# Layer 0 attention: probabilities turned as halves of 64 rows, both groups in one two-bank tile

## The chip, the cores and the metric

The kernel runs as one launch on the 8 cores of one Trainium2 chip. The metric is device time of the slowest core, in microseconds. Three runs of the kernel before took 398.96, 400.28 and 427.25 us, median 400.28.

## The reference

Two transformer layers on x of shape (4, 512, 128). Each is `x + gate * attention(h)` and then `x + gate * ffn(h)`, where h is a layer norm of x, scaled and shifted. The change lies in the attention of layer 0 ("path attention"), 32 heads of width 8, cut to what matters:

```
Mw     = where(strict, wh @ wh.T * beta, 0)            # wh: normalised directions, per head
Bmat   = solve_triangular(Mw + I, where(strict, wh @ kh.T * beta, 0))
logits = (qh @ kh.T - where(incl, qh @ wh.T, 0) @ Bmat) * SCALE
p      = softmax(where(incl, logits, -1e30))           # causal, 512 x 512 per head
o      = p @ vh                                        # per head, then @ o_w.T
```

Layer 1 has plain attention with 16 heads of 64; both feed-forward parts quantise their operands in blocks of 16.

## The kernel before, in words

Two cores share one of the four batches. Both run the whole layer 0 attention of their batch; the other parts of the program (the start, the sweep that builds keys and directions, the output projection, both feed-forwards, layer 1) are not touched by the change.

`path_attention` (L704) works on the 32 heads as two groups (`NG` = 2) of 16 heads, and on the 512 tokens as 64 chunks (`NCH`) of `C` = 8 tokens. For one chunk i and one group r the 128 partitions are 16 heads times 8 query tokens, and the free axis is the tokens that the chunk may see, 8(i+1) of them, which fill `tiles(i)` = 1, 2, 3 or 4 column tiles of 128. The 128 pairs (r, i) are taken in the order chunk by chunk, both groups of a chunk next to one another (`order`). `BCH` = 4 chunks make a block.

Five engines work on it, each with its own list of instructions, tied by semaphores:

- TensorE, `scores` (L829): for a chunk, the product that carries z on (L842) and the scores (L850), each as two products of 64 rows and 64 columns. Every fp32 product is two instructions.
- VectorE, `largest` (L938): copies the chunk's own 8 logits into the scores' bank (L946) and takes the negated maximum (L948).
- ScalarE, `keep_moved` (L907) copies z back from PSUM (L914); L926 takes the exponential of the scores, giving the probabilities `prob`, and their sum.
- TensorE, `turn` (L854): transposes the probabilities tile by tile, 128 x 128, against the identity (L860), into bank `ps_t[n % 2]`: the first group uses one bank, the second group the other.
- VectorE, `copy_turned` (L775): copies such a bank to `probT[r][kb % 2]` in SBUF (L783), one copy for each chunk and group.
- TensorE, `values` (L864): once all four chunks of a block are copied, probabilities times values for the block (L877), once per group.
- GpSimd builds the block-diagonal operands of the coming block (L533) and sums the outputs of finished blocks.

The loops of TensorE and VectorE go over pairs, that is over both groups of a chunk. For pair p, TensorE issues the scores of chunk p, then, where a block came ready, `values` of both groups, then the turn of chunk p - 1 (`LT` = 2 positions behind). VectorE does `largest` for both groups of chunk p, then `copy_turned` for both groups of chunk p - 1. Values of block kb stand in the pair of chunk 4 kb + 5. In some of the first 36 pairs VectorE also does steps that round the weights of the feed-forward (`split_round`). The turn of position n waits for the exponential of n and for the copy of n - 2, which is the same bank.

After the last chunk, TensorE turns chunk 63 in pair 64 and does the last values in pair 65. Then `spread_sums` multiplies the reciprocals of the sums into the layout of the output, `stay_awake(.., 2)` (L1025) issues two products of 128 x 512 whose result nobody reads, and VectorE extracts the last outputs and divides.

Both `probT` and `prob` are allocated in `program` (L1470) and kept over two stages; the sweep ahead of the path attention uses `probT` as scratch space.

Of the kernel before, what the change touches and what calls it, by code (L numbers as in the profile page):

```python
# [21 lines left out]
P = 128  # L22
# [5 lines left out]
TT = T // P  # L28
# [6 lines left out]
HALF = P // 2  # L35
HH8 = HG // 2
NG = H0 // HG
# [666 lines left out]
def path_attention(nc, keep):  # L704
# [6 lines left out]
    with ExitStack() as ctx:  # L711
# [14 lines left out]
        ps_t = [m.ps(f"t{r}", [P, 512]) for r in range(2)]  # L726
# [4 lines left out]
        t_copied = [m.sem(f"t_copied{r}") for r in range(2)]  # L731
# [43 lines left out]
        def copy_turned(vec, n):  # L775
            r, i = order[n]
            kb = i // BCH
            vec.wait_ge(t_done, n + 1)
            if kb >= 2:

                vec.wait_ge(pv_done, v_blocks.index((r, kb - 2)) + 1)
            j = tiles(i)
            nc.vector.tensor_copy(probT[r][kb % 2][:, 0:j, i % BCH, :], ps_t[n % 2][:, 0:j * P].rearrange("p (j f) -> p j f", f=P))\  # L783
                .then_inc(t_copied[n % 2], 1)

        with nc.Block() as block:
# [41 lines left out]
            def _(pe):  # L828
# [25 lines left out]
                def turn(n):  # L854
                    pe.wait_ge(exp_done, n + 1)
                    if n >= 2:
                        pe.wait_ge(t_copied[n % 2], n // 2)
                    r, i = order[n]
                    for j in range(tiles(i)):
                        ins = nc.tensor.transpose(ps_t[n % 2][:, j * P:(j + 1) * P], prob[r][i % BCH][:, j * P:(j + 1) * P],  # L860
                                                  keep["ident"][:])
                    ins.then_inc(t_done, 1)

                def values(r, kb):  # L864
                    for i in range(kb * BCH, (kb + 1) * BCH):
                        pe.wait_ge(t_copied[pos[r, i] % 2], pos[r, i] // 2 + 1)
# [23 lines left out]
                for pair in range(0, END, NG):  # L890
# [4 lines left out]
                    for n in both:  # L895
                        if n in values_at:
                            values(*values_at[n])
                    for n in both:
                        if LT <= n < S + LT:
                            turn(n - LT)  # L900
# [5 lines left out]
            def _(act):  # L906
# [9 lines left out]
                for n in range(S):  # L916
# [6 lines left out]
                    if i >= BCH:  # L923

                        act.wait_ge(t_done, pos[r, i - BCH] + 1)
                    nc.scalar.activation(prob[r][i % BCH][:, 0:size(i)], ps_s[n % 3][:, 0:size(i)], ACT.Exp,  # L926
                                         bias=nmax[:, col:col + 1], accum_out=rsum[:, col:col + 1]).then_inc(exp_done, 1)
                    if extract_at.get(n, LAST_OWN) < LAST_OWN:
# [5 lines left out]
                        nc.scalar.copy(own_raw[:].rearrange("p c h i -> p (c h i)"), ps_o[:]).then_inc(own_copied, 1)  # L934

# [534 lines left out]
def program(nc, a, out):  # L1470

    with ExitStack() as ctx:
# [9 lines left out]
        with ExitStack() as path:  # L1482
            m = Names(nc, path, "keep")
            keep["probT"] = [[m.sb(f"probT{r}{k}", [P, TT, BCH, P]) for k in range(2)] for r in range(NG)]
# [82 lines left out]
```

## Time and profile before

| what | us |
|---|---|
| profiled execution, whole | 400.4 |
| span of its slowest core (core 5) | 398.6 |
| spans of the eight cores | 395.4 to 398.6 |
| TensorE products busy | 344.2 (86%) |
| VectorE busy | 318.2 (80%) |
| ScalarE busy | 194.5 (49%) |
| GpSimd busy | 181.3 (45%) |
| L860 transposes, 320 | 52.9 |
| L783 copies of turned probabilities, 128 | 56.5 |

The stage of the path attention lasts on core 5 from about 106.5 to 258 us. "Busy" of TensorE counts overlapping pipelined instructions once, and the end of each is modelled, so a busy TensorE need not be at its peak. The mean granted TensorE clock over the span, as a share of full speed, was 0.949 on core 5 and between 0.957 and 0.978 on the others. Full speed is 2.4 GHz, the other level is half of it.

### The profile page before, as it was taken

The page shows a single profiled execution, that of the slowest core. Times are in us where ns is not written, and L with a number is a line of the kernel's source. Part 1 is how long each engine was busy: PE and PEld are TensorE (multiplying, and loading weights), DVE is VectorE, ACT ScalarE, POOL GpSimd, SP SyncE. Part 2 cuts the span into 40 slices and gives each one's busy share as a digit, 9 for nine tenths or more (in the row PEclk, how much of TensorE's full clock was granted, in tenths as well). Part 3 has the DMA queues.
Part 4 walks back from the last instruction along what each step waited for, and adds up shares of the span by engine and source line. Part 5 has one row for each costly group of instructions (what it writes and reads, how often), then busy time and mean ns, then how long its engine had stood idle before and what let it go on. Part 6 is the DMA issues. An engine that isn't in the chain of part 4 may idle for free. (4 is left out here: it accounts for less than half of the span.)

```text
span 398.6 us, 8262 instructions; the slowest of 8 cores (395.4 to 398.6 us)
## 1 busy us (share of the span) xinstructions
PE 344.2 (86%) x2986; PEld 192.1 (48%) x2986; DVE 318.2 (80%) x750; ACT 194.5 (49%) x566; POOL 181.3 (45%) x213
## 2 busy tenths in 40 slices
PE   2695886778999899999999999887989979999886
PEld 1232443443666566655555555543544434446533
DVE  3887499999887988988888878969967577776594
ACT  1277100104377668878888676322112367766311
POOL 7993266664579969685344355110011544400000
PEclk9899589999955899999999999999999999999999
DMA  7940000000000000000000000000000000000000
GB/s 187 262 158 0 3 0 0 0 0 2 1 2 3 1 4 2 2 2 2 2 3 2 2 2 2 2 2 0 0 0 2 0 0 2 2 1 2 2 0 13
DMA packets 3754, 6.69 MB, mean 17 GB/s; under 512 B 1611, under 2 KB 2635, under 8 KB 3499
## 3 DMA queue, kind: packets, MB, share of 16 engines
q1 hardware_dynamic: 3603, 5.92, 5.0%
q8 instruction: 24, 0.39, 0.4%
q0 software_dynamic: 112, 0.26, 0.4%
q14 instruction: 15, 0.12, 0.1%
HBM read 6.05 MB, written 0.13 MB: 15 GB/s over the span
## 5 line engine op out<-in xcount | busy, mean ns | idle before, releaser
L850 PE MATMUL path_s<-keep_z,path_bdq 64*64 64x32 f32 (+59 forms) x480 | 75.0, 430 | 2.1 <-ACT keep_prob L926 2.1
L842 PE MATMUL path_z<-keep_z,path_bdh 64*64 64x32 f32 (+58 forms) x472 | 70.2, 423 | 0.0
L783 DVE COPY keep_probT<-path_t 128x128 f32<-128x128 f32 (+3 forms) x128 | 56.5, 483 | 14.7 <-PE path_t L860 14.7
L926 ACT ACTIVATE keep_prob<-path_s,path_nmax 128x8 f32<-128x8 f32 (+42 forms) x128 | 61.2, 481 | 11.7 <-DVE path_nmax L948 9.8
L948 DVE TENSOR_REDUCE path_nmax<-path_s 128x1 f32<-128x8 f32 (+42 forms) x128 | 54.9, 429 | 4.4
L914 ACT COPY keep_z<-path_z 128x8 f32<-128x8 f32 (+61 forms) x124 | 44.0, 371 | 23.1 <-PE path_z L842 20.6
L860 PE MATMUL path_t<-keep_ident,keep_prob 128*128 128x128 f32 x320 | 52.9, 298 | 0.7 <-DVE keep_probT L783 0.7
L860 PEld LDWEIGHTS path_t<-keep_ident,keep_prob 128*128 128x128 f32 x320 | 35.4, 147 | 24.3 <-issue 13.7
L664 PE MATMUL sweep_v<-keep_probT,keep_same 128*128 128x512 f32 (+7 forms) x64 | 28.9, 580 | 13.6 <-DVE keep_probT L579 13.6
L842 PEld LDWEIGHTS path_z<-keep_z,path_bdh 64*64 64x64 f32 x472 | 29.5, 151 | 22.7 <-issue 15.4
L533 POOL TENSOR_TENSOR path_bdh<-keep_seen,keep_same 128x256 f32<-128x256 f32 x30 | 25.7, 856 | 28.6 <-PE path_s L850 28.3
L850 PEld LDWEIGHTS path_s<-keep_z,path_bdq 64*64 64x64 f32 x480 | 29.1, 150 | 4.3 <-ACT keep_prob L926 3.0
L1376 ACT ACTIVATE att_prob<-att_s,att_nmax 128x512 f32<-128x512 f32 x32 | 21.8, 687 | 14.8 <-DVE att_nmax L1424 14.8
L613 ACT ACTIVATE keep_lg<-sweep_l,sweep_masked 128x64 f32<-128x64 f32 x16 | 4.7, 376 | 48.6 <-PE sweep_l L681 48.6
L642 POOL TENSOR_TENSOR sweep_kprod<-keep_moved,keep_w 128x64 f32<-128x64 f32 (+6 forms) x14 | 18.7, 1336 | 16.7 <-DVE keep_moved L601 16.6
L533 POOL TENSOR_TENSOR path_bdq<-keep_seen,keep_same 128x256 f32<-128x256 f32 x30 | 26.1, 871 | 0.0
L926 ACT ACTIVATION_READ_ACCUMULATOR keep_prob<-path_s,path_nmax 128x1 f32 x128 | 25.4, 198 | 0.0
L877 PE MATMUL path_o<-keep_probT,keep_v 128*32 128x128 f32 (+3 forms) x640 | 24.5, 287 | 0.3 <-DVE keep_probT L783 0.3
L946 DVE COPY path_s<-keep_lg 128x8 f32<-128x8 f32 x128 | 20.6, 161 | 3.8 <-PE path_s L850 2.0
L1424 DVE TENSOR_REDUCE att_nmax<-att_s 128x2 f32<-128x1024 f32 x16 | 19.6, 1223 | 4.0 <-PE att_s L1272 4.0
L664 PEld LDWEIGHTS sweep_v<-keep_probT,keep_same 128*128 128x128 f32 x64 | 11.4, 215 | 22.8 <-DVE keep_probT L579 17.4
L1029 PE MATMUL ffn_psx<-keep_wqkvT,keep_ident 128*128 128x512 f32 x46 | 21.1, 593 | 0.0
(265 smaller groups left out, 655.1 us busy)
## 6 DMA issues: line engine op xcount, KB each, us to landing
keep_wqkvT<-in_wqkvT SPq DMA_DIRECT2D x1, 1536.0 KB
keep_wg<-in_wg SPq DMA_DIRECT2D x1, 704.0 KB
start_qkvb<-in_qkvb SPq DMA_DIRECT2D x1, 512.0 KB, 5.0
keep_b_v<-in_b_v SPq DMA_DIRECT2D x1, 512.0 KB
keep_woT<-in_woT SPq DMA_DIRECT2D x1, 512.0 KB
start_wmod<-in_wmod SPq DMA_DIRECT2D x2, 192.0 KB, 5.5
start_wmod<-in_wmod SPq DMA_DIRECT2D x1, 384.0 KB, 6.2
keep_wd<-in_wd SPq DMA_DIRECT2D x1, 352.0 KB
```

What stands on the lines that cost most here:

```text
L533: return eng.tensor_tensor(dst[:].rearrange("p c (h d) -> p c h d", d=HD), src[:, :, k * BCH:(k + 1) * BCH].rearrange("p d c -> p c d").un ...
L664: ins = nc.tensor.matmul(ps_v[g][:, lo:c0 + BANK, :].rearrange("p c n -> p (c n)"), keep["same"][:], prod[g][:, lo:c0 + BANK, :].rearrange ...
L783: nc.vector.tensor_copy(probT[r][kb % 2][:, 0:j, i % BCH, :], ps_t[n % 2][:, 0:j * P].rearrange("p (j f) -> p j f", f=P))\
L842: ins = nc.tensor.matmul(ps_z[n % 2][rows, 0:C * i], block_h(r, i // BCH)[rows, i % BCH, :], now[rows, :], start=True, stop=True)
L850: ins = nc.tensor.matmul(ps_s[n % 3][rows, 0:C * i], block_q(r, i // BCH)[heads, i % BCH, :], now[heads, :], start=True, stop=True)
L860: ins = nc.tensor.transpose(ps_t[n % 2][:, j * P:(j + 1) * P], prob[r][i % BCH][:, j * P:(j + 1) * P], keep["ident"][:])
L877: ins = nc.tensor.matmul(ps_o[q0:q0 + QH * HD, (r * OCH + at) * QH * C:(r * OCH + at + BCH) * QH * C] .rearrange("p (c f) -> p c f", c=BCH ...
L914: nc.scalar.copy(z[r][(i + 1) % 2][:, 0:C * i], ps_z[n % 2][:, 0:C * i]).then_inc(z_copied, 1)
L926: nc.scalar.activation(prob[r][i % BCH][:, 0:size(i)], ps_s[n % 3][:, 0:size(i)], ACT.Exp, bias=nmax[:, col:col + 1], accum_out=rsum[:, co ...
L948: nc.vector.tensor_reduce(nmax[:, col:col + 1], ps_s[n % 3][:, 0:size(i)], AX_X, ALU.max, negate=True).then_inc(max_done, 1)
L1029: nc.tensor.matmul(bank[:], keep["ident"][:], keep["wqkvT"][:, 0, 0:512], start=True, stop=True)
L1376: nc.scalar.activation(prob[n % 2][k][:], ps_s[n % 2][:, k, :], ACT.Exp, bias=nmax[:, n, k:k + 1], accum_out=rsum[:, n, k:k + 1]).then_inc ...
```

## The change

Four things are done in `path_attention`, and one in the allocation.

The bank pair `ps_t[0]`, `ps_t[1]` becomes one tile `ps_t` of two banks. Bank a no longer belongs to a group but to a half of the partitions: each 128 x 128 transpose becomes two, of rows 0 to 63 into bank 0 and of rows 64 to 127 into bank 1. Both groups of a chunk lie side by side in each bank, group r at column (r * 4 + j) * 64 for tile j. `t_done` counts chunks, not positions: it is raised once, after both groups are turned.

`copy_turned` acts once for a chunk, on the first group's turn. It waits for `t_done` and copies bank 0 and bank 1, each for both groups, into `probT_both`. The turn of a chunk waits, at its first group, for both copies of the chunk before; `values` waits once, for all copies of its block. ScalarE waits for `t_done` of chunk i - 4 before it writes `prob` again.

For the last chunk VectorE copies bank 0 alone; bank 1 is copied by ScalarE, after its last exponential.

In the pair after the last chunk, `stay_awake` issues two products ahead of the last turn, into a bank of scores that is free.

`probT` becomes one tile for both groups for each of its two buffers, and the old names are views of it.

```diff
-        ps_t = [m.ps(f"t{r}", [P, 512]) for r in range(2)]
+        ps_t = m.ps("t", [P, 2, 512])
-        t_copied = [m.sem(f"t_copied{r}") for r in range(2)]
+        t_copied = m.sem("t_copied")
@@ copy_turned
-            vec.wait_ge(t_done, n + 1)
-            if kb >= 2:
-
-                vec.wait_ge(pv_done, v_blocks.index((r, kb - 2)) + 1)
-            j = tiles(i)
-            nc.vector.tensor_copy(probT[r][kb % 2][:, 0:j, i % BCH, :], ps_t[n % 2][:, 0:j * P].rearrange("p (j f) -> p j f", f=P))\
-                .then_inc(t_copied[n % 2], 1)
+            if r == 0:
+                vec.wait_ge(t_done, i + 1)
+                if kb >= 2:
+
+                    vec.wait_ge(pv_done, v_blocks.index((NG - 1, kb - 2)) + 1)
+                turned = ps_t[:].rearrange("p a (r j f) -> p a r j f", r=NG, f=HALF)
+                for a in range(2 if i < NCH - 1 else 1):
+                    nc.vector.tensor_copy(keep["probT_both"][kb % 2][:, :, 0:tiles(i), i % BCH, a * HALF:(a + 1) * HALF],
+                                          turned[:, a, :, 0:tiles(i), :]).then_inc(t_copied, 1)
@@ turn
+                    r, i = order[n]
                     pe.wait_ge(exp_done, n + 1)
-                    if n >= 2:
-                        pe.wait_ge(t_copied[n % 2], n // 2)
-                    r, i = order[n]
+                    if i and r == 0:
+                        pe.wait_ge(t_copied, 2 * i)
                     for j in range(tiles(i)):
-                        ins = nc.tensor.transpose(ps_t[n % 2][:, j * P:(j + 1) * P], prob[r][i % BCH][:, j * P:(j + 1) * P],
-                                                  keep["ident"][:])
-                    ins.then_inc(t_done, 1)
+                        for a in range(2):
+                            rows = slice(a * HALF, (a + 1) * HALF)
+                            at = (r * TT + j) * HALF
+                            ins = nc.tensor.transpose(ps_t[:, a, at:at + HALF], prob[r][i % BCH][rows, j * P:(j + 1) * P],
+                                                      keep["ident"][rows, rows])
+                    if r == NG - 1:
+                        ins.then_inc(t_done, 1)
@@ values
-                    for i in range(kb * BCH, (kb + 1) * BCH):
-                        pe.wait_ge(t_copied[pos[r, i] % 2], pos[r, i] // 2 + 1)
+                    pe.wait_ge(t_copied, 2 * (kb + 1) * BCH)
@@ TensorE's loop, between values and turn
+                    if pair == S:
+                        stay_awake(nc, keep, ps_s[S % 3], 2)
@@ ScalarE
-                        act.wait_ge(t_done, pos[r, i - BCH] + 1)
+                        act.wait_ge(t_done, i - BCH + 1)
@@ ScalarE, after its loop
+                act.wait_ge(t_done, NCH)
+                act.wait_ge(pv_done, NG * (NCH // BCH - 2))
+                nc.scalar.copy(keep["probT_both"][(NCH // BCH - 1) % 2][:, :, :, BCH - 1, HALF:P],
+                               ps_t[:].rearrange("p a (r j f) -> p a r j f", r=NG, f=HALF)[:, 1]).then_inc(t_copied, 1)
@@ program
-            keep["probT"] = [[m.sb(f"probT{r}{k}", [P, TT, BCH, P]) for k in range(2)] for r in range(NG)]
+            keep["probT_both"] = [m.sb(f"probT{k}", [P, NG, TT, BCH, P]) for k in range(2)]
+            keep["probT"] = [[keep["probT_both"][k][:, r] for k in range(2)] for r in range(NG)]
```

## Rows read from the trace of the kernel before

**Rows 1.** Busy time in four stretches (us busy, instructions, PEclk = granted clock), core 5.
```profile
107.00:131.00 24.00, 23.57 (x324) 15.32 (x324) 18.70 (x99) 18.10 (x97) 20.88 (x24) 0.57 0.01 3
131.00:167.00 36.00, 33.93 (x484) 21.25 (x484) 32.55 (x114) 27.40 (x108) 28.70 (x33) 0.95 0.01 2
167.00:208.00 41.00, 41.00 (x552) 24.05 (x550) 34.98 (x98) 33.89 (x101) 21.70 (x26) 1.00 0.01 3
208.00:256.00 48.00, 47.06 (x580) 26.02 (x582) 40.92 (x89) 32.42 (x83) 19.54 (x24) 1.00 0.01 2
```

The columns of rows 1 are: the stretch, its length, then busy time and instructions of TensorE's products, its weight loads, VectorE, ScalarE and GpSimd, then the granted clock, the DMA share and GB/s.

**Rows 2.** Waits in the stage, 107 to 256 us (total us, times, longest).
```profile
DVE keep_probT L783 <- PE path_t L860: 14.7, 14, 2.0
```

**Rows 3.** Timeline of TensorE, chunks 54 to 57 (start, us, instruction).
```profile
219.70 1.09 PE L860 MATMUL path_t<-keep_ident,keep_prob 128*128 128x128 f32 x8
...
221.14 0.53 PE L842 MATMUL path_z<-keep_z,path_bdh 64*64 64x432 f32 x2
221.15 0.53 PE L850 MATMUL path_s<-keep_z,path_bdq 64*64 64x432 f32 x2
221.50 0.53 PE L842 MATMUL path_z<-keep_z,path_bdh 64*64 64x432 f32 x2
...
228.71 0.60 PE L842 MATMUL path_z<-keep_z,path_bdh 64*64 64x456 f32 x2
...
230.40 2.36 PE L877 MATMUL path_o<-keep_probT,keep_v 128*32 128x128 f32 x64
```

**Rows 4.** Timeline of VectorE, the same chunks.
```profile
220.39 1.29 DVE L783 COPY keep_probT<-path_t 128x512 f32<-128x512 f32 x2 [1.90 <-PE path_t L860]
...
225.90 1.28 DVE L783 COPY keep_probT<-path_t 128x512 f32<-128x512 f32 x2
...
228.60 1.28 DVE L783 COPY keep_probT<-path_t 128x512 f32<-128x512 f32 x2
...
233.38 1.29 DVE L783 COPY keep_probT<-path_t 128x512 f32<-128x512 f32 x2 [1.97 <-PE path_t L860]
```

**Rows 5.** Timeline, transposes of weights in the feed-forward behind the stage.
```profile
264.87 0.80 PE L1099 MATMUL ffn_psm<-keep_ident,keep_wg 88*128 88x88 f32 x8 [0.30 <-PEq L1002]
```

**Rows 6.** Groups by form, 90 to 280 us (busy us, mean ns, idle before).
```profile
L783 DVE COPY keep_probT<-path_t 128x512 f32<-128x512 f32 x32 | 20.5, 683 | 6.7 <-PE path_t L860 6.7
...
L934 ACT COPY path_own_raw<-path_o 128x512 f32<-128x512 f32 x7 | 4.1, 584 | 0.7 <-PE path_o L877 0.5
...
L1029 PE MATMUL path_s<-keep_wqkvT,keep_ident 128*128 128x512 f32 x4 | 1.9, 592 | 0.0
```

**Rows 7.** Timelines of VectorE and TensorE, a block with three tiles.
```profile
187.32 1.02 DVE L783 COPY keep_probT<-path_t 128x384 f32<-128x384 f32 x2 [1.20 <-PE path_t L860]
...
189.69 1.01 DVE L783 COPY keep_probT<-path_t 128x384 f32<-128x384 f32 x2
...
191.89 1.01 DVE L783 COPY keep_probT<-path_t 128x384 f32<-128x384 f32 x2
...
197.31 1.02 DVE L783 COPY keep_probT<-path_t 128x384 f32<-128x384 f32 x2 [0.90 <-PE path_t L860]
...
193.91 0.52 PE L842 MATMUL path_z<-keep_z,path_bdh 64*64 64x360 f32 x2
...
196.73 0.87 PE L860 MATMUL path_t<-keep_ident,keep_prob 128*128 128x128 f32 x6
```

**Rows 8.** Timeline of VectorE, a pair with one tile at the low clock.
```profile
121.90 0.17 DVE L946 COPY path_s<-keep_lg 128x8 f32<-128x8 f32 x1 [0.18 <-PE path_s L850]
```

**Rows 9.** Timeline, the last turn and the last values.
```profile
253.17 1.23 PE L860 MATMUL path_t<-keep_ident,keep_prob 128*128 128x128 f32 x8 [0.66 <-DVE keep_probT L783]
...
254.67 1.96 PE L877 MATMUL path_o<-keep_probT,keep_v 128*32 128x128 f32 x64 [0.28 <-DVE keep_probT L783]
```

**Rows 10.** The same 20 us on core 0 and on core 5 (columns as rows 1).
```profile
110.00:130.00 20.00, 17.57 (x312) 11.48 (x309) 16.06 (x84) 13.89 (x79) 18.51 (x21) 1.00 0.01 3
...
110.00:130.00 20.00, 20.00 (x268) 12.65 (x268) 15.56 (x79) 14.87 (x76) 16.96 (x19) 0.51 0.01 2
```

## The prediction

> **What bounds the kernel now.** The change touches only the path attention of layer 0, so I first cut the span into that stage's four quarters by busy time per engine [rows 1]. A chunk's probabilities fill one, two, three or four column tiles of 128, and the quarters are those counts. TensorE is busy almost throughout, VectorE is next: it stands idle 5.3, 3.4, 6.0 and 7.1 us of them, 21.8 us in all, and 14.7 us of that is one wait, the copy of turned probabilities for the turn itself [rows 2]. That says that turning faster can pay, and that VectorE's own work caps what it pays.
>
> Then the order of time inside one block of four pairs of chunks, with four tiles a chunk. On TensorE a pair is scores (S), the turn of the pair before (T), and at every fourth pair the values (V) between them. T is eight transposes in 1.09 us, from 219.70; S starts at 228.71 and runs to 230.40, V another 2.30 us behind it [rows 3]. VectorE starts the two copies of a pair at 220.39 behind 1.90 us of waiting, runs without a gap at 2.70 us a pair (225.90 to 228.60), and starts copies again at 233.38 behind 1.97 us of waiting [rows 4]. So both engines are full in three pairs of four, and only the pair with the values, where T stands behind V, leaves VectorE idle. A block takes 12.99 us.
>
> **What the change does to T.** Each 128x128 transpose becomes two of 64 rows. A half has the same 128 stationary columns but 64 moving ones. Three rows bear on the price. The transposes now run at (1.09 - 0.27) / 7 = 0.117 us each, including one wait between the groups. Eight transposes with 128 stationary and 88 moving columns run at (0.80 - 0.24) / 7 = 0.080 us (0.24 being about the last one's pipeline time) [rows 5]: the pace follows the moving columns, and loading 128 stationary columns takes no longer than 0.08 us. Four products on separate quarters of the array, two of z and two of the scores, start together, and the next four 0.36 us later, which is one product's streaming time [rows 3]; so instructions on different rows of the array do overlap when they write different banks, and the two halves write different banks (`ps_t[:, a]`). The pair of halves is therefore bounded below by 64 columns, 0.053 us (half of 0.107), and above by two halves one after the other, each held by its load, 0.12 to 0.16 us. I take 0.06 us, because the nearest rows overlap fully. With four tiles T is then 7 x 0.06 = 0.42 us between first and last start instead of 0.82, and 0.45 us less with the shorter last one; with three, two and one tiles 0.35, 0.25 and 0.17 us less (0.2 where the clock is low). The 320 transposes (sixteen chunks each of one, two, three and four tiles, two groups) become 640 instructions.
>
> The Trainium skill's page "TensorE: Matmul & The Clock Gate", section "LDWEIGHTS (loading the stationary operand)", says that a load costs its columns over 1.2 GHz whatever its rows: an estimate of 107 ns for a half here, so that by the page T would shrink by nothing.
>
> **What VectorE keeps.** Copies stay at two a pair. Each now takes 64 rows of both groups, 2 x tiles x 64 columns, as many as before: 683 ns with four tiles [rows 6]. The shorter runs of 64 I price at 0 (bounds: 0, and 0.05 us a copy, an allowance: the reduce and copy rows show a time that goes by columns alone). The total falls by one copy, the very last. Two waits get tighter. The copies start only when both groups are turned; that costs nothing in three pairs of four, where VectorE is still in its reductions, and is in the term below for the fourth. And T waits for both copies of the pair before, not for one bank. Queued behind it on TensorE are the next scores, and for these VectorE waits.
>
> **The sum.** One block with four tiles, from the start of copies behind V (time 0), with both tighter waits: two pairs of VectorE, 2 x 2.70 = 5.40; the third pair's copies, 1.28, to 6.68; T may start at 6.8 and gives TensorE to S at 7.4; S 1.69, to 9.1; V 2.30, to 11.4; T and the signal to VectorE 0.78 (0.42 + 0.27 + 0.08), to 12.15. That is 0.85 less than 12.99. VectorE's own four pairs take 10.8, so it still waits, but only 1.3 us. Three such blocks and the piece before the last turn give 2.75 us. With three tiles: 2 x 2.20 + 1.01 + 0.1 + 0.46 for T, then S and V 2.82, then 0.65 = 9.45 against 9.99 [rows 7]: 0.55 a block, four blocks 2.15 us. With two tiles VectorE's pace swallows the middle and only the T behind V is shorter: 0.25 and 0.2 a block, 0.85 us. With one tile VectorE waits for scores 0.18 us a pair [rows 8] and some more at a values pair; I give 0.12 us a pair, 1.9 us for sixteen. Sum 7.65 us.
>
> The end. The last turn now stands behind two extra 128x512 products, four instructions at (1.9 - 0.59) / 3 = 0.43 us each [rows 6], 1.75 us in all. They start about 0.6 us behind the start of T(62), the turn of chunks 62, and end at 2.35. T(63) waits anyway for VectorE's last reductions and copies, 1.45 + 1.28 us behind the copies that released T(62), so to about 2.75: the busy products are hidden with 0.4 us to spare, and without that cover would cost their 1.75. T(63) before started at 253.17, behind 0.66 us of wait for one copy [rows 9]; it now waits for both, 0.2 us later in VectorE's chain. From its start to the last values it took 1.50 (254.67); now T 0.77 and one copy, VectorE's of the first bank beside ScalarE's of the second (584 ns for 512 columns [rows 6]), 0.68, as long. Together 0.2 us later. Semaphore instructions: three waits fewer ahead of V and one fewer a pair, under V and S; 0.
>
> 7.65 - 0.2 = 7.4 us off. The profiled execution took 400.4 us (span 398.6 and 1.8 around it); the median of the runs is 400.28. So 393.0 us, 1.8% less. Bounds by the same rows: at most VectorE's 21.8 us of idle, at least nothing.
>
> **Rivals.**
> 1. *T doesn't shrink.* Either the halves' loads hold them, as the page's rule has it, or the two row groups take turns. At 0.107 us a pair of halves the time is 400.5; at 0.12, T is 0.1 us longer with four tiles and every wait for both copies shows, 0.2 us a block over 16 blocks and 0.5 us at the end: 404. Against it: the 0.080 us of rows 5 and the overlap of rows 3. For it: no row shows a transpose on part of the array's rows. Chance 0.15.
> 2. *VectorE catches up.* If the copies and turns interleave better than my chain, TensorE's saving of 16 x (0.45 + 0.35 + 0.25 + 0.2) = 20 us shows for more than a third of it. Against it: VectorE has no gap in three of four pairs. About 14 us: 386. Chance 0.09.
> 3. *The clock (the other side).* On this core the first quarter ran at a granted clock of 0.57 of full speed; in the same 20 us a core at 1.00 got through 312 matmuls and this one through 268 [rows 10], so 20 us at the low level cost 2.8 us there, 0.14 a us; where TensorE is the bound the price goes to 0.5 a us. It is the stretch of the shortest products. The change shortens T by half just there and leaves pauses where VectorE sets the pace. If the low level then lasts from the first quarter into the second and third, 24 us more at 0.3 a us cancel the gain; beyond that the kernel is slower: 401 to 409, middle 404. The Trainium skill (the same page, "Part 4: PE-mode transpose") holds that transposes do not count as TensorE activity for the clock: by that the shorter T would not matter to it. Against the rival: from 167 us on the clock was 1.00 with TensorE at 100% [rows 1], and 10% less of it leaves it nine tenths full. Chance 0.10.
>
> **Chances.** My chain 0.66 (389.5 to 397: the upper end if 0.05 us a copy or a late T eats half; the lower if VectorE's first pair of each block loses its small gap too). Rivals 0.15, 0.09, 0.10. About 2% is what a measurement of this kernel can tell from no change: below 392.3 lies a third of my chain (0.23) and rival 2, 0.32; above 408.3 a bit of rival 3, 0.03; between, 0.65. For 8 in 10 the range takes in my chain (0.65), the upper half of rival 2 (0.04), the lower halves of rivals 1 and 3 (0.11): 388.5 to 401.5.
>
> **What would show it.** Right: transposes 640 strong, halves starting in twos, 0.42 to 0.5 us between a four-tile T's first and last start; VectorE's wait for T falls from 14.7 us to about 8; 2.7 us a pair without V unchanged; a four-tile block of 12.1 to 12.2 us. Wrong: the two halves start 0.05 us or more apart, copies longer than 0.72 us with four tiles, a low granted clock beyond 145 us, or T(63) starting more than 3 us behind T(62).

## The result

The changed kernel took 398.44 us (median of 20 runs) against 399.99 us for the kernel before in the same series: a ratio of 0.9962, 95% interval 0.995 to 0.9974. It is faster by 1.5 us, a fifth of the 7.4 us that were forecast, and the time lies inside the stated range.

The stage is measured here on each core from VectorE's first copy of own logits to the first product of the output projection. Its median over the eight cores fell from 152.40 to 150.22 us. What follows the stage took 137.8 us on some cores and 139.1 on others, before and after alike: where it took 139.1, the granted clock was at its low level for 3.4 us somewhere between 373 and 380 us. That was so on two cores of eight in the profile before and on four in the profile after, and it can move the time of the slowest core by as much as the change does. In some executions one die is slower in later parts of the program, so the experiments are read by stages and blocks, not by spans.

The busy rows of the changed kernel and its two groups around the turn, from its page (engine, busy us, share, instructions; then line, engine, operation, count, busy us, mean ns, idle before):

```profile
PE 337.0 (85%) x3310; PEld 187.6 (47%) x3310; DVE 315.1 (79%) x749; ACT 194.0 (49%) x567; POOL 181.7 (46%) x213
...
L785 DVE COPY keep_probT<-path_t 128x128 f32<-128x128 f32 (+3 forms) x127 | 55.8, 480 | 14.8 <-PE path_t L865 14.6
...
L865 PE MATMUL path_t<-keep_ident,keep_prob 64*128 64x64 f32 x640 | 35.4, 238 | 5.3 <-DVE keep_probT L785 3.7 <-ACT keep_prob L933 0.3
```

The transposes fell from 52.9 us of busy time to 35.4. VectorE's copies cost what they did (480 ns in the mean, 483 before), and VectorE waits for the turn as long as before: 14.6 us against 14.7 [rows 2]. The four stretches of rows 1 after the change (slowest core, same columns):

```profile
107.00:131.00 24.00, 22.62 (x366) 16.15 (x364) 18.96 (x100) 17.61 (x98) 21.04 (x24) 0.60 0.01 3
131.00:167.00 36.00, 33.43 (x572) 20.64 (x568) 31.66 (x115) 27.74 (x111) 29.68 (x34) 0.98 0.01 3
167.00:208.00 41.00, 38.97 (x660) 21.90 (x660) 35.46 (x99) 33.16 (x101) 22.32 (x27) 1.00 0.01 3
208.00:256.00 48.00, 44.99 (x713) 23.90 (x706) 41.17 (x90) 33.37 (x84) 20.48 (x25) 1.00 0.01 2
```

TensorE, full in the third stretch and nearly so in the fourth before [rows 1], now has idle time there. VectorE's busy time rose by 0.5 us at most in any of them. What TensorE saved was turned into waiting. The waits of the stage say for what (107 to 256 us; total, times, longest):

```profile
PEld path_t L865 <- ACT keep_prob L933: 22.0, 42, 1.0
...
DVE keep_probT L785 <- PE path_t L865: 14.6, 14, 1.7
...
PEld path_o L882 <- DVE keep_probT L785: 8.6, 14, 1.0
...
PE path_t L865 <- DVE keep_probT L785: 3.7, 16, 0.3
```

The same waits in the kernel before (core 5):

```profile
PEld path_o L877 <- DVE keep_probT L783: 3.0, 7, 0.6
...
PE path_t L860 <- DVE keep_probT L783: 0.7, 1, 0.7
```

The values (`path_o`) now wait for VectorE's copies in 14 places, 8.6 us, where it was 3.0 us before, and the turn waits for them in 16, where it did so once.

A table by blocks shows where the 2.2 us came from. A block runs from the start of the copies of chunk i to those of chunk i + 4; the numbers are medians over the eight cores. From chunk 20 on the cores agree to 0.15 us, other than in `relief_after` (up to 1.2) and in two blocks of `split2` (up to 0.7). In the first five blocks they differ by up to 2.2 us, with where the low clock fell on each, so these medians are less firm. The kernels below the second row are the experiments.

```
copies of chunk      0     4     8    12    16    20    24    28    32    36    40    44    48    52    56  stage
tiles                1     1     1     1     2     2     2     2     3     3     3     3     4     4     4
before            5.26  6.45  6.77  6.76  8.31  8.36  7.37  8.35 10.00  9.97 10.00 10.53 12.55 12.99 13.01  152.4
after             5.22  6.15  6.73  6.55  8.50  8.32  7.32  8.85 10.21  9.95  9.75 10.07 12.17 12.38 12.18  150.2
full              5.71  6.55  6.77  6.60  9.55  8.69  7.51  8.48 10.36 10.23 10.06 10.64 12.61 12.99 13.01  156.7
relief_before     5.16  6.37  6.77  6.53  7.13  7.34  6.98  7.54  9.66  9.97 10.00 10.53 12.55 12.99 13.01  148.0
relief_after      5.25  6.09  6.62  6.99  8.62  7.22  6.63  7.75  9.45  9.02  8.90  9.45 11.09 11.47 11.50  141.6
nr_before         5.28  6.43  6.01  7.28  8.30  8.36  7.37  7.77  9.55  9.97 10.00 10.53 12.55 12.99 13.01  151.3
nr_after          5.23  6.15  6.73  6.99  9.64  8.33  7.32  7.64  9.75  9.95  9.75 10.07 12.18 12.38 12.18  150.1
turnfirst         4.79  5.53  6.32  8.38  7.31  8.22  8.21  8.42  9.66  9.90 10.16 10.01 11.18 12.28 12.56  149.9
splitonly         4.80  6.29  6.37  9.00  7.88  8.07  7.45  8.03  9.20  9.54  9.65  9.88 11.39 11.99 12.10  148.3
split             4.79  5.72  6.37  9.57  7.20  7.44  7.84  7.93  8.76  9.51  9.80  9.83 10.90 11.90 12.22  146.8
split2            4.79  5.72  6.38  7.15  8.22  7.15  7.08  8.28  8.68  9.25  9.80  9.83 10.90 11.90 12.22  144.4
```

By tiles the change gave -0.6, +0.6, -0.5 and -1.8 us, where the forecast had -1.9, -0.85, -2.15 and some -2.7. From chunk 20 on, where the medians are firm, it gave -1.9 us in all. In the two blocks of chunks 28 and 32 it lost 0.7 us.

One block with four tiles, in time. TensorE and VectorE of the changed kernel (start, us, instruction, idle before):

```profile
218.44 0.71 PE L865 MATMUL path_t<-keep_ident,keep_prob 64*128 64x64 f32 x16
219.20 1.29 DVE L785 COPY keep_probT<-path_t 128x512 f32<-128x512 f32 x2 [1.67 <-PE path_t L865]
...
224.52 1.28 DVE L785 COPY keep_probT<-path_t 128x512 f32<-128x512 f32 x2
225.94 0.71 PE L865 MATMUL path_t<-keep_ident,keep_prob 64*128 64x64 f32 x16 [0.29 <-DVE keep_probT L785]
...
227.20 1.28 DVE L785 COPY keep_probT<-path_t 128x512 f32<-128x512 f32 x2
228.53 2.36 PE L882 MATMUL path_o<-keep_probT,keep_v 128*32 128x128 f32 x64 [0.18 <-DVE keep_probT L785]
...
230.82 0.71 PE L865 MATMUL path_t<-keep_ident,keep_prob 64*128 64x64 f32 x16
...
231.57 0.69 DVE L785 COPY keep_probT<-path_t 128x512 f32<-128x512 f32 x1 [1.60 <-PE path_t L865]
```

The reader is to see three things. The turn is 0.71 us long, not 1.09 [rows 3]. VectorE's copies run at 2.67 us a pair without a gap. And the values start at 228.53, 0.05 us behind the end of the fourth pair's copies (227.20 + 1.28), not when the scores end. So the cycle of this block (chunk 52) is three of VectorE's pairs and its copies (9.28), V (2.29), and the turn until the next copies start (0.75), 12.37 us with the small gaps. TensorE's saving lies in none of these but the last.

In the block of chunk 36, with three tiles, the copies and TensorE's list had ended together before the change already. The timeline of the kernel before:

```profile
183.88 1.01 DVE L783 COPY keep_probT<-path_t 128x384 f32<-128x384 f32 x2
184.88 1.92 PE L877 MATMUL path_o<-keep_probT,keep_v 128*32 128x128 f32 x48
...
186.74 0.87 PE L860 MATMUL path_t<-keep_ident,keep_prob 128*128 128x128 f32 x6
```

and of the kernel after, the same chunks:

```profile
183.66 1.01 DVE L785 COPY keep_probT<-path_t 128x384 f32<-128x384 f32 x2
...
184.72 1.92 PE L882 MATMUL path_o<-keep_probT,keep_v 128*32 128x128 f32 x48
...
186.58 0.59 PE L865 MATMUL path_t<-keep_ident,keep_prob 64*128 64x64 f32 x12
...
187.21 1.02 DVE L785 COPY keep_probT<-path_t 128x384 f32<-128x384 f32 x2 [1.30 <-PE path_t L865]
```

Before, V started at 184.88 as the copies ended at 184.89. It did not wait for them: TensorE has no gap there, and with VectorE relieved (`relief_before` below) this block keeps its 9.97 us. After, V started at 184.72, 0.05 us behind copies that ended at 184.67, and TensorE had idled 0.11 us ahead of it. Counted from the start of the block that is 7.46 us instead of 7.53: the copies let the values start only 0.07 us sooner. From the turn's start to VectorE's copies it was 0.58 us before (187.32 [rows 7] less 186.74) and is 0.63: the shorter turn of both groups takes as long as the first group's half of the long turn. Nothing is left of the gain.

The block of chunk 32 lost 0.2 us in the same two places. Before:

```profile
174.07 1.01 DVE L783 COPY keep_probT<-path_t 128x384 f32<-128x384 f32 x2
...
174.92 1.92 PE L877 MATMUL path_o<-keep_probT,keep_v 128*32 128x128 f32 x48
```

and after:

```profile
173.72 1.01 DVE L785 COPY keep_probT<-path_t 128x384 f32<-128x384 f32 x2
...
174.78 1.92 PE L882 MATMUL path_o<-keep_probT,keep_v 128*32 128x128 f32 x48 [0.16 <-DVE keep_probT L785]
```

Before, V started 0.16 us ahead of the end of the second copy (175.08), as the first group's values need the first copy alone. Now they need both, and V starts 0.05 us behind the end of the second.

### The profile page after: what moved, and what is told of

Same layout as the page of the kernel before. It is cut to its first block and busy times, and to the rows that moved or that the text cites. A ratio compares the mean times of both kernels' runs of the same rounds, so it can differ in the third digit from the quotient of the medians.

```text
span 397.1 us, 8742 instructions; the slowest of 8 cores (393.3 to 397.1 us)
## 1 busy us (share of the span) xinstructions
PE 337.0 (85%) x3310; PEld 187.6 (47%) x3310; DVE 315.1 (79%) x749; ACT 194.0 (49%) x567; POOL 181.7 (46%) x213
## 5 line engine op out<-in xcount | busy, mean ns | idle before, releaser
L852 PE MATMUL path_s<-keep_z,path_bdq 64*64 64x32 f32 (+59 forms) x480 | 76.8, 430 | 1.1 <-ACT keep_prob L933 1.0
L785 DVE COPY keep_probT<-path_t 128x128 f32<-128x128 f32 (+3 forms) x127 | 55.8, 480 | 14.8 <-PE path_t L865 14.6
L921 ACT COPY keep_z<-path_z 128x8 f32<-128x8 f32 (+61 forms) x124 | 41.6, 369 | 12.7 <-PE path_z L844 11.6
L865 PEld LDWEIGHTS path_t<-keep_ident,keep_prob 64*128 64x128 f32 x640 | 27.0, 144 | 30.2 <-ACT keep_prob L933 22.0
L865 PE MATMUL path_t<-keep_ident,keep_prob 64*128 64x64 f32 x640 | 35.4, 238 | 5.3 <-DVE keep_probT L785 3.7
L852 PEld LDWEIGHTS path_s<-keep_z,path_bdq 64*64 64x64 f32 x480 | 27.0, 147 | 7.0 <-ACT keep_prob L933 5.7
L1040 PE MATMUL ffn_psx<-keep_wqkvT,keep_ident 128*128 128x512 f32 x46 | 22.6, 628 | 0.0
L664 PEld LDWEIGHTS sweep_v<-keep_probT,keep_same 128*128 128x128 f32 x64 | 11.4, 215 | 22.7 <-DVE keep_probT L579 17.3
L882 PEld LDWEIGHTS path_o<-keep_probT,keep_v 128*32 128x32 f32 (+3 forms) x640 | 16.0, 112 | 12.6 <-DVE keep_probT L785 8.6
```

The costliest lines, as they stand in the source:

```text
L664: ins = nc.tensor.matmul(ps_v[g][:, lo:c0 + BANK, :].rearrange("p c n -> p (c n)"), keep["same"][:], prod[g][:, lo:c0 + BANK, :].rearrange ...
L785: nc.vector.tensor_copy(keep["probT_both"][kb % 2][:, :, 0:tiles(i), i % BCH, a * HALF:(a + 1) * HALF], turned[:, a, :, 0:tiles(i), :]).th ...
L852: ins = nc.tensor.matmul(ps_s[n % 3][rows, 0:C * i], block_q(r, i // BCH)[heads, i % BCH, :], now[heads, :], start=True, stop=True)
L865: ins = nc.tensor.transpose(ps_t[:, a, at:at + HALF], prob[r][i % BCH][rows, j * P:(j + 1) * P], keep["ident"][rows, rows])
L882: ins = nc.tensor.matmul(ps_o[q0:q0 + QH * HD, (r * OCH + at) * QH * C:(r * OCH + at + BCH) * QH * C] .rearrange("p (c f) -> p c f", c=BCH ...
L921: nc.scalar.copy(z[r][(i + 1) % 2][:, 0:C * i], ps_z[n % 2][:, 0:C * i]).then_inc(z_copied, 1)
```

## The experiments

Theory A: VectorE's pairs and its copies, with the values and the turn waiting for both groups' copies, take what the halves save. Rival B: the halves themselves lose it inside TensorE. Theory D, for the two-tile blocks: a small VectorE step now meets a GpSimd instruction.

**full: the halves undone, the waits kept.**

```diff
-                        for a in range(2):
-                            rows = slice(a * HALF, (a + 1) * HALF)
-                            at = (r * TT + j) * HALF
-                            ins = nc.tensor.transpose(ps_t[:, a, at:at + HALF], prob[r][i % BCH][rows, j * P:(j + 1) * P],
-                                                      keep["ident"][rows, rows])
+                        ins = nc.tensor.transpose(ps_t[:, r, j * P:(j + 1) * P], prob[r][i % BCH][:, j * P:(j + 1) * P],
+                                                  keep["ident"][:])
... and the copies of both engines laid out by groups again
```

> The changed kernel with whole 128x128 transposes again (bank = group), all else of the change kept: one t_done a chunk, copies only after both groups, a turn and the values wait for both copies. Block times are from the start of the copies behind one values to the next. Theory A (the combined waits cost what the halves gain): with four tiles a block stays bound by TensorE, 13.0 to 13.2 us (before 12.99, after 12.2 to 12.4); with three tiles VectorE's three pairs, the values' wait for both groups, V and the full T give 10.2 to 10.3 (before 9.97, after 9.95); the stage of the attention 154 to 155.5 us against 152.4 before and 150.2 after. Rival B (the waits are free, the gain is lost elsewhere): blocks as before, 9.97 and 12.99, stage 152.4.

The stage took 156.7 us, more than the 154 to 155.5 expected; on the cores it was 154.9 to 157.2. With four tiles the blocks are 12.61, 12.99 and 13.01, those of before: TensorE binds them. With three tiles they are 10.36, 10.23, 10.06 and 10.64, by 0.36, 0.26, 0.06 and 0.11 us longer than before. So the combined waits cost 0.8 us there, and 2.2 us in the blocks with fewer tiles, part of which is clock: only 0.6 of these 2.2 lie in the blocks of chunks 20 to 28, where the cores agree. The halves alone, after against full, give 0.15, 0.28, 0.31 and 0.57 us a three-tile block and 0.44, 0.61 and 0.83 with four. Its waits:

```profile
DVE keep_probT L785 <- PE path_t L862: 18.6, 14, 2.2
...
PEld path_o L879 <- DVE keep_probT L785: 6.6, 13, 0.8
```

The waits alone bring VectorE's wait for the turn from 14.7 to 18.6 us, and the halves take it back to 14.6. That is why this wait looked untouched by the change.

The other way round, halves with copies for each group, was not tried: both groups' results share the two banks, so VectorE would read a bank while TensorE still writes the other group's columns into it. The Trainium skill ("PSUM — Partial Sum Buffer", "PSUM bank collisions raise a hardware error") calls this an error that the hardware does not arbitrate; no run here shows it.

**relief_before and relief_after: VectorE relieved in both kernels.**

```diff
-                    nc.vector.tensor_reduce(nmax[:, col:col + 1], ps_s[n % 3][:, 0:size(i)], AX_X, ALU.max,
+                    nc.vector.tensor_reduce(nmax[:, col:col + 1], keep["ident"][:, 0:C], AX_X, ALU.max,
...
-                                         bias=nmax[:, col:col + 1], accum_out=rsum[:, col:col + 1]).then_inc(exp_done, 1)
+                                         bias=nmax[:, col:col + 1], scale=0.001, accum_out=rsum[:, col:col + 1]).then_inc(exp_done, 1)
```

> The kernel before with VectorE relieved: the maximum is taken over 8 columns of a constant instead of up to 512 logits, and the exponential gets a scale of 0.001 so that it stays finite; so the softmax is not computed. The reduce falls from 0.6 to 0.17 us with four tiles. Theory A (before, TensorE bound the four-tile blocks): a four-tile block stays at 12.8 to 13.0 us. Rival C (VectorE bound them already before the change): it falls below 12.3.

> The changed kernel with the same relief of VectorE (maximum over 8 constant columns, scale 0.001; the softmax is not computed). Theory A (VectorE's reductions and copies cap the gain): with VectorE out of the way the shorter T shows in full, a four-tile block of 11.2 to 11.7 us, 1.3 to 1.7 less than the relieved kernel before (without relief the difference is 0.6), and the stage 5 to 8 us shorter than that of the relieved kernel before. Rival B (the gain is lost inside TensorE, by drains or issue around the halves): the difference stays at 0.6 a block and about 2 us for the stage.

These two kernels leave out the softmax's maximum, so they serve for timing alone. The relieved kernel before keeps its four-tile blocks to the hundredth, 12.55, 12.99, 13.01, and the three-tile blocks of chunks 36, 40 and 44 as well, 9.97, 10.00 and 10.53: there TensorE set the pace, not VectorE. In the block of chunk 32 VectorE had a part, as it falls from 10.00 to 9.66, though TensorE was busy without a gap in it [rows 1]. The relieved changed kernel has 11.09, 11.47 and 11.50, by 1.5 us less in each, and the stage is 6.4 us shorter, 141.6 against 148.0. Two of its cores had a granted clock of 0.81 up to 190 us and took 145.6 and 145.8; the other six took 139.6 to 142.4, against 147.3 to 148.1 in the relieved kernel before. Timeline of VectorE, relieved kernel before, then after:

```profile
214.62 1.29 DVE L783 COPY keep_probT<-path_t 128x512 f32<-128x512 f32 x2 [2.45 <-PE path_t L860]
217.26 1.29 DVE L783 COPY keep_probT<-path_t 128x512 f32<-128x512 f32 x2 [0.16 <-PE path_t L860]
...
227.62 1.29 DVE L783 COPY keep_probT<-path_t 128x512 f32<-128x512 f32 x2 [2.45 <-PE path_t L860]
```

```profile
218.91 1.29 DVE L785 COPY keep_probT<-path_t 128x512 f32<-128x512 f32 x2 [2.51 <-PE path_t L865]
221.17 1.29 DVE L785 COPY keep_probT<-path_t 128x512 f32<-128x512 f32 x2 [0.23 <-PE path_t L865]
...
230.39 1.29 DVE L785 COPY keep_probT<-path_t 128x512 f32<-128x512 f32 x2 [2.52 <-PE path_t L865]
```

Both now wait for the turn in every pair, so TensorE paces both, at 2.64 us a pair before and 2.26 after. The halves are worth 6.4 us where VectorE has room, and 2.2 where it has not. Rival B falls: nothing inside TensorE takes the gain. In the blocks of chunks 36 to 44 the halves are worth 0.95 to 1.10 us here, and 0.02 to 0.46 with VectorE's full work.

**nr_before and nr_after: the rounding of the third weight left out.**

```diff
-                            for k in range(3) for d, step in ((0, 0), (1, 1), (2, 2), (3, 3), (7, 5))}
+                            for k in range(2) for d, step in ((0, 0), (1, 1), (2, 2), (3, 3), (7, 5))}
...
-                              for k in range(3) for late, first, end in ((0, 4, 5), (1, 6, 10))}
+                              for k in range(2) for late, first, end in ((0, 4, 5), (1, 6, 10))}
```

> The changed kernel without the rounding steps of the third weight (on VectorE in the pairs of chunks 24 to 35 and their GpSimd steps), so that weight stays unrounded. The block of chunks 28 to 32 took 8.35 us before and 8.85 after; one rounding step in it (L139) took 0.17 us before and 0.70 after. Theory D (that step now meets a GpSimd instruction and waits it out): without the steps the block takes 7.3 to 7.5 us, and the kernel before without them 7.3 to 7.5 as well, so that the loss of 0.5 us is gone. Rival E (the two-tile blocks lose 0.5 us by the combined waits): the changed kernel stays 0.3 to 0.5 us behind the kernel before without them, at 7.8 to 8.

> The kernel before without the rounding steps of the third weight, which stays unrounded; the pair to the changed kernel without them, whose blocks of chunks 28 and 32 took 7.64 and 9.75 us. Theory D (the 0.5 us there was a meeting of one rounding step with a GpSimd instruction): block 28 takes 7.5 to 7.7 us and block 32 9.7 to 10.0, so that the change loses nothing in these two without the steps. Rival E (combined waits): 7.1 to 7.3 in block 28.

The third weight stays unrounded in both. Without the steps the block of chunk 28 takes 7.77 us before and 7.64 after, where 7.3 to 7.7 had been expected; with them 8.35 and 8.85. The loss of 0.5 us is gone. The block of chunk 32 stays 0.20 us longer (9.55, 9.75), so that one is the combined waits, as its timeline above has it. The step in question, with GpSimd beside it, in the timeline of before:

```profile
163.08 0.85 POOL L533 TENSOR_TENSOR path_bdh<-keep_seen,keep_same 128x256 f32<-128x256 f32 x1
163.79 0.17 DVE L139 TENSOR_SCALAR path_inv<-path_inv 128x22 f32<-128x22 f32 x1
163.88 0.86 POOL L533 TENSOR_TENSOR path_bdq<-keep_seen,keep_same 128x256 f32<-128x256 f32 x1
```

and of after:

```profile
162.69 0.88 POOL L533 TENSOR_TENSOR path_bdq<-keep_seen,keep_same 128x256 f32<-128x256 f32 x1
162.89 0.71 DVE L139 TENSOR_SCALAR path_inv<-path_inv 128x22 f32<-128x22 f32 x1
```

Before, it came 0.14 us ahead of the end of one GpSimd instruction (163.93) and took 0.17 us. After, it came 0.2 us behind the start of one, and ended at 163.60, as that one ended at 163.57. It has 22 columns in either case. This step runs three times in the stage on each core, 48 times in the two profiles: it took from 0.17 to 0.83 us, and it always ended 0.03 to 0.04 us behind the GpSimd instruction that was running when it started. The Trainium skill ("SBUF — State Buffer", "Terms") says that VectorE and GpSimd arbitrate for a shared pair of ports, held for a whole instruction while the loser is blocked; these rows agree, 0.71 us against 0.17.

**nobusy and dvelast: the two edits at the end.**

```diff
-                    if pair == S:
-                        stay_awake(nc, keep, ps_s[S % 3], 2)
```

> The changed kernel without the two busy products ahead of the last turn. Theory A (they are hidden behind VectorE's last copies): from the copies of chunk 60 to the last turn 7.01 us as with them, the stage 150.2 us on the cores without a second stretch at the low clock, the granted clock 1.00 to the end of the stage. Rival F (they keep the clock up): a stretch at the low level at the end of the stage, the values from the last turn on 1 us or more longer.

Up to the last turn nothing changed (7.01 us from the copies of chunk 60, as with them), so they are hidden, as the prediction's sum has it. But the stage took 152.7 us, not 150.2. From the last turn to the output projection it was 8.75 us on three cores and 9.01 on four, in place of 7.38; on core 5 it stayed at 7.38. The rest of the 2.5 us is the low-clock stretch at the start of the stage, which was longer on more of the cores here: where it was equal, the stage took 151.5 us against 150.2, and 153.5 against 151.9. The stretch 247 to 258 us on core 0, without them and then with them (columns as rows 1):

```profile
247.00:258.00 11.00, 8.05 (x91) 5.30 (x92) 7.00 (x10) 1.90 (x5) 1.51 (x1) 0.84 0.01 1
```

```profile
247.00:258.00 11.00, 9.89 (x114) 5.14 (x112) 8.82 (x15) 2.62 (x7) 1.51 (x1) 1.00 0.01 2
```

The granted clock, 0.84 of full speed against 1.00, shows a stretch at the 1.2 GHz level. On seven of eight cores the mean over 240 to 260 us was 0.91. Ahead of it TensorE had idled 2.08 us before the last turn. Core 5 had idled 2.09 us and stayed at 1.00, so the idle time alone does not decide it. In no other profile of these kernels did the clock fall there. So the two products save 1.4 to 1.6 us on seven cores, which the prediction never counted: my sum held the clock at 1.00 with or without them.

```diff
-                for a in range(2 if i < NCH - 1 else 1):
+                for a in range(2):
... and the copy at the end of ScalarE's list left out
```

> The changed kernel with the last second bank copied by VectorE, not ScalarE. Theory A (the last values wait for both copies, and the two lie in a row): the last values start 2.1 us behind the last turn in place of 1.50, the reciprocals 0.6 us later, the stage 0.6 us longer, 150.8. Rival: no difference, as the reciprocals bind the end: 150.2.

The last values start 2.09 us behind the last turn, in place of 1.50. The rest of the tail is unchanged, 2.02 and 3.86. The stage went to 152.4, but 1.6 us of that lies in the blocks of chunks 12 and 16 (0.4 and 1.2), where the clock varies from core to core. Cores with equal clock tell the price: where the low stretch at the start of the stage lasted 20.5 us, the stage took 150.7 on two cores here and 150.1 to 150.2 on five of the changed kernel. ScalarE's share of the last copy is worth 0.6 us; it made up for the turn that now waits for both copies.

**turnfirst, splitonly, split, split2: the idle time attacked where the runs had put it.** VectorE waits because the turn stands behind two groups' values. `turnfirst` puts the turn ahead of the values; `splitonly` puts the second group's values one pair later; `split` does both:

```diff
-        values_at = {pos[r, k * BCH + BCH - 1] + LT + NG: (r, k) for r, k in v_blocks}
+        values_at = {pos[r, k * BCH + BCH - 1] + LT + NG + (NG if r and k < NCH // BCH - 1 else 0): (r, k) for r, k in v_blocks}
-        extract_at = {pos[NG - 1, ob * OCH + OCH - 1] + LT + 2: ob for ob in range(NCH // OCH)}
+        extract_at = {pos[NG - 1, ob * OCH + OCH - 1] + LT + 2 + NG * (ob < LAST_OWN): ob for ob in range(NCH // OCH)}
... (below: turnfirst)
-                    for n in both:
-                        if n in values_at:
-                            values(*values_at[n])
                     if pair == S:
                         stay_awake(nc, keep, ps_s[S % 3], 2)
                     for n in both:
                         if LT <= n < S + LT:
                             turn(n - LT)
+                    for n in both:
+                        if n in values_at:
+                            values(*values_at[n])
```

> The changed kernel with a new order on TensorE: the turn goes ahead of the values in every pair, and the second group's values (and ScalarE's copy of the outputs behind them) go one pair later. Theory A (VectorE idles 14.6 us for the turn that stands behind both groups' values): the idle time shrinks to under 6 us, a four-tile block from 12.2 to 12.4 down to 11.0 to 11.8 us, a three-tile block from 9.95 to 9.1 to 9.6, the stage 143 to 147 us. Rival B (the pair is bound by something else, as ScalarE's chain): blocks stay within 0.2 us.

> The changed kernel with the turn ahead of the values in the pair that has both, nothing else moved. Theory A: VectorE's wait for the turn (14.6 us) goes, but the scores of the next pair now stand behind both groups' values, so VectorE waits for scores: a four-tile block 11.9 to 12.2 us against 12.2 to 12.4, the stage 147 to 149.5 us. Rival (order inside the pair is free): 150.2.

> The changed kernel with the second group's values one pair later and the turn left behind the values. Theory A: the turn stands behind one group's values, 1.15 us, in two pairs of four, which VectorE's reductions cover in part: a four-tile block 11.2 to 12.0 us, the stage 146 to 149 us. Rival: 150.2, as TensorE's sum is the same.

> Turn ahead of the values and the second group's values one pair later, on the changed kernel, timed. Its stage took 146.8 us in the first look, 5.6 less than before and 3.4 less than the changed kernel; the rest of the program is the same. Expected 394 to 395.5 us, a ratio to before of 0.986 to 0.989.

`turnfirst` gave a stage of 149.9 us, where 147 to 149.5 had been expected, and so almost nothing: VectorE's wait for the turn went (0.9 us left), and it waits 12.5 us for the scores in its place. `splitonly` gave 148.3, with 10.8 us of waiting for the turn; `split` gave 146.8 and, profiled again, 147.2. The expected 143 to 147 was met at its edge. The waits were to fall under 6 us and were 10.7 (9.6 for the scores, 1.1 for the turn), and the three- and four-tile blocks came down in part only (9.83, 12.22). Timed, `split` took 395.65 us at best (394 to 395.5 expected); no ratio is given for it. In the block of chunk 12 it lost 3 us to a new wait, VectorE's for the first weight's last GpSimd step, 2.2 us. `split2` starts the second and third weight's rounding one pair later:

```diff
-        vector_rounds_at = {NG * (BCH + 3 * BCH * k + d): SPLIT_STEPS * k + step
+        vector_rounds_at = {NG * (BCH + 3 * BCH * k + d + (k > 0)): SPLIT_STEPS * k + step
```

> As the one before, with VectorE's rounding steps of the second and third weight one pair later. In the first look VectorE waited 2.2 us at chunk 15 for GpSimd to finish the first weight (block of chunks 12 to 16 9.57 us in place of 6.6). Expected: that block 7.2 to 7.8 us, the stage 145 us, 392.5 to 394 us, a ratio of 0.981 to 0.985.

It took 393.91 us, the median of six (the kernel before 401.63 in the same series), a ratio to the kernel before of 0.9813 (0.9772 to 0.9854), and the stage 144.4 us, 8.0 less than before and 5.8 less than the changed kernel. Its waits (same view as above):

```profile
DVE path_s L957 <- PE path_s L852: 8.6, 21, 0.7
...
DVE keep_probT L785 <- PE path_t L865: 1.1, 1, 1.1
...
DVE path_amax L133 <- POOL keep_wg L151: 0.2, 1, 0.2
```

VectorE's 14.6 us at the turn became 8.6 us at the scores and 1.1 at the turn. This version beats both kernels. The new order was not tried without the halves, so what it gives alone is not known.

## Why the prediction was wrong

The direction was right and the size wrong by a factor of nearly five: 7.4 us expected, 1.5 measured (2.2 in the stage). The time lies in the range of 388.5 to 401.5, but outside the 389.5 to 397 of the chain itself; what took it in was the room left for rivals 1 and 3, and neither came. By the prediction's own steps:

- **The price of the turn held.** Halves start in twos, 3 to 7 ns apart where the turn follows other work and up to 0.04 us apart where TensorE had waited ahead of it, and in both cases a pair follows the next at 0.063 us (0.06 taken). A four-tile turn is 0.49 us from first to last start, 0.42 expected; its busy time fell by 0.38 us. Rival 1 is out: a pair of halves, each with 128 stationary columns, follows the next at 0.063 us, so no load of 0.107 us stands between them.
- **The step that failed** is, in "The sum", "S 1.69, to 9.1; V 2.30, to 11.4". It lets the values start when TensorE has the scores behind it. They also wait for VectorE's copies of the pair just before, which stand behind three of VectorE's pairs, not two: by the prediction's own figures 3 x 2.70 + 1.28 = 9.4. In the four-tile block of chunk 52 that chain reaches V at 9.33 instead of 9.1, so 12.38 instead of 12.15. With three tiles it is the block of chunk 40 that the sum describes: 7.66 instead of about 7.35, so 9.75 instead of 9.45. TensorE did set the pace of these blocks before, as the prediction has it; what it missed is that VectorE's copies ended only 0.5 us ahead of V in the first of them and 0.16 us in the second, so that they bind as soon as the turns get shorter.
- **One block stood for all.** The 0.85 us of four tiles came from a block of 12.99 and was multiplied; the blocks gave 0.38, 0.61 and 0.83. That the first and the last took 12.17 and 12.18 us, next to the 12.15 of the sum, is chance: the first has shorter logits and was 12.55 before, the last has values of 1.89 us instead of 2.29. The 0.55 us of three tiles gave -0.21, 0.02, 0.25 and 0.46. In the block of chunk 36 the copies let V start only 0.07 us sooner. In that of chunk 32 V waits for both groups' copies where it needed one, 0.2 us. The prediction named the tighter waits, but let them cost nothing beyond its chain, which has no wait of V in it.
- **Two tiles**: 0.85 us of gain expected, 0.6 of loss measured. 0.5 us is the meeting of one rounding step with a GpSimd instruction; that a faster TensorE moves VectorE's small steps against GpSimd's was in no term.
- **One tile**: 1.9 expected, 0.6 measured. `full` loses about 0.4 us against before in these blocks and the halves win 1.0 back. How much of either is clock was not taken apart; that stays open.
- **The end**: 0.2 us later expected at the last turn, 0.24 measured; V followed at 1.50 as said. Missed: the reciprocals, one copy earlier on VectorE, start 1.36 us behind the last turn instead of 1.87, and the projection came 0.28 us forward. So the end was no longer than before (14.39 us from the copies of chunk 60 to the projection, 14.43 before), not 0.2 longer. The busy products cost nothing, as said, but they are not free of effect: without them the clock fell on seven cores.
- **Rival 2** (VectorE catches up, 14 us) did not come: VectorE bound the blocks sooner, not later. Even with VectorE relieved in both kernels the halves are worth 6.4 us (`relief_after`). **Rival 3** (the clock) did not come: the granted clock in the first two stretches was 0.60 and 0.98, 0.57 and 0.95 before [rows 1].
- **The remaining 0.6 us** between stage and time: four cores of eight had 1.3 us more behind the stage, against two before. The experiments show 137.8 and 139.1 in kernels of both kinds; a cause was not tested.

## What to carry to other kernels

Before pricing a shorter instruction, write the cycle out with every wait of every instruction in it, and ask of each start which of its waits ends last, and how close behind it the next one ends: in one block here the shorter turns brought the values forward by 0.07 us, and then VectorE's copies held them. A TensorE without gaps does not rule out a second limit: in the block of chunk 32 before, less work on VectorE alone gave 0.34 us. When two groups' results come to share a bank, the waits that must be merged are part of the price, and they can be measured alone. An order that puts the long product behind the short one and spreads it over two pairs, with the rounding moved to suit, gave 5.8 us of the stage on top of the 2.2 of the shorter instruction.

## What the runs showed of the hardware

Two fp32 transposes of 64 rows on the two halves of the array, writing different banks, follow one another at 0.063 us for both; one of 128 rows takes 0.109 (0.117 in the prediction, which has a wait in it). A VectorE step of 22 columns took 0.17 us when it met the end of a GpSimd instruction and 0.71 us when it met its start, and in all 48 cases it ended 0.03 to 0.04 us behind that instruction. The profile shows that wait as busy time of VectorE. And with TensorE idle for 2.08 us ahead of the last turn, the granted clock fell to its low level on seven of eight cores; with two products that nobody reads in this gap it was 1.00 there on all eight.
